# Transformer layers in fp32 on one core: all engines' instructions of the second stage in another order, with TensorE's waits split from its matmuls

## The edit

All five engines get another order of their pieces in a body, and `HOLD` gets other banks. The body of TensorE is cut at another point, so that `k3`, `mean` and `q3` stand at the head of the next body. TensorE's waits become calls of their own (`take` for the bank, `..._due` for the operands) ahead of the matmuls. Four of them stand earlier than the matmuls that they serve: the bank of `up1` ahead of the `score2` matmuls, bank and weights of `v0` ahead of `turn1`, the bank of `k2` ahead of `weigh3`, bank and operands of `norm2` ahead of `score1`. A finished step is stored in body b+2 and no longer at the head of body b+3. Three bodies, and no longer four, are unrolled ahead of the loops. SyncE loads `xs` ahead of the second pair of projection weights. The arithmetic stays the same. TensorE's order after the change, in words of `HOLD`:

The diff, cut to its core:

```diff
@@ -1107,7 +1107,6 @@
         END = STEPS - 1
         y = tab[:, :, :, :, :].rearrange("p a b c n -> p (a b c) n")
         x1 = [t[:, :, :, :].rearrange("p a b n -> p (a b) n") for t in (sq, m1)]
-        Y_BANK = (0, 1, 4, 5)
 
...
@@ -1127,12 +1126,12 @@
 
 
         HOLD = [
-            ("var", 2, 3), ("turn0", 1, 0), ("v3", 1, 2), ("weigh0", 1, 4), ("norm3", 1, 0), ("gate1", 2, 7),
-            ("gate0", 2, 2), ("score2", 1, 4), ("q0", 0, 0), ("k0", 0, 4), ("up1", 2, 3), ("turn1", 1, 6),
-            ("v0", 0, 2), ("weigh1", 1, 6), ("norm0", 0, 4), ("k1", 0, 0), ("q1", 0, 4), ("score3", 1, 6),
-            ("v1", 0, 2), ("turn2", 1, 6), ("up0", 2, 2), ("weigh2", 1, 6), ("norm1", 0, 0), ("score0", 0, 2),
-            ("out", 2, 6), ("turn3", 1, 4), ("q2", 0, 0), ("weigh3", 1, 4), ("k2", 0, 6), ("wo", 1, 3),
-            ("score1", 0, 0), ("norm2", 0, 6), ("mean", 1, 3), ("q3", 0, 4), ("v2", 0, 2), ("k3", 0, 6),
+            ("k3", 1, 6), ("mean", 2, 4), ("q3", 1, 0), ("var", 2, 2), ("v3", 1, 4), ("turn0", 1, 2),
+            ("norm3", 1, 6), ("weigh0", 1, 4), ("gate0", 2, 2), ("gate1", 2, 6), ("score2", 1, 4), ("up1", 2, 7),
+            ("q0", 0, 0), ("k0", 0, 4), ("turn1", 1, 6), ("v0", 0, 2), ("weigh1", 1, 6), ("norm0", 0, 4),
+            ("score3", 1, 0), ("v1", 0, 4), ("k1", 0, 2), ("q1", 0, 4), ("turn2", 1, 6), ("up0", 2, 0),
+            ("weigh2", 1, 6), ("norm1", 0, 4), ("score0", 0, 2), ("out", 2, 5), ("turn3", 1, 6), ("q2", 0, 0),
+            ("weigh3", 1, 2), ("k2", 0, 6), ("wo", 1, 2), ("score1", 0, 0), ("norm2", 0, 6), ("v2", 0, 4),
         ]
         PLACE = {name: i for i, (name, _, _) in enumerate(HOLD)}
...
@@ -1148,6 +1147,10 @@
         def banks(name):
             first = HOLD[PLACE[name]][2]
             return range(first, first + (1 if name in ONE else 2))
+
+
+        HELD_LAST = {c: max((back, i) for i, (name, back, _) in enumerate(HOLD) if c in banks(name)) for c in range(8)}
+        Y_BANK = [c for c in range(8) if HELD_LAST[c] < (HOLD[PLACE["var"]][1], PLACE["var"])]
...
@@ -1267,51 +1270,54 @@
                     load_tables(l)
                 if live(b, 0):
                     load_projections(b, l, k == 0, (0, 1))
-                if live(b, 3):
-                    store(b - 3)
-                if live(b, 2):
-                    load_w2(b - 2, l, k == 2)
                 if live(b, 1):
                     rotated(b - 1, 2)
                 if live(b, 0):
+                    load_xs(b)
+                if live(b, 1):
+                    rolled(b - 1, 1)
+                if live(b, 1):
+                    rotated(b - 1, 3)
+                if live(b, 0):
+                    rotated(b, 0)
+                if live(b, 1):
+                    load_wo(b - 1, l, k == 1)
+                if live(b, 0):
                     load_projections(b, l, k == 0, (2, 3))
-                if live(b, 0):
-                    load_xs(b)
-                if live(b, 1):
-                    rolled(b - 1, 1)
-                if live(b, 1):
-                    rotated(b - 1, 3)
-                if live(b, 0):
-                    rotated(b, 0)
+                if live(b, 1):
+                    load_w2(b - 1, l, k == 1)
                 if live(b, 0):
                     rotated(b, 1)
                 if live(b, 1):
                     load_vectors(b - 1, l, k == 1)
                 if live(b, 0):
+                    rolled(b, 0)
+                if live(b, 0):
                     load_xr(b)
-                if live(b, 0):
-                    rolled(b, 0)
+                if live(b, 2) and not is_body(b, END + 2):
+                    store(b - 2)
                 if live(b, 1):
                     load_w1(b - 1, l, k == 1)
-                if live(b, 0):
-                    load_wo(b, l, k == 0)
...
-            body(STEPS, DEPTH, 0)
-            sp.wait_ge(s_sqs, at(END, 3))
-            sp.dma_start(rows(0, 4), tokens(x1d, 0, 4)).then_inc(x1_in, 16)
-            for which in range(2):
-                sp.wait_ge(s_nf[which], at(END, 3))
-            sp.dma_start(rows(4, 8), tokens(x1d, 4, 8)).then_inc(x1_in, 16)
-            body(STEPS + 1, DEPTH, 1)
...
+            for b in range(STEPS, STEPS + 2):
+                body(b, DEPTH, b - STEPS)
+                if b == END + 1:
...
@@ -1337,20 +1343,60 @@
                         i -= 1
                 return bank(name)
 
+
+
+            def due(s, value):
+                pe.wait_ge(s, value)
+                pe.sem_inc(held["pe"], 1)
+
+            def weights_due(n, g):
+                due(wg_in[g], 16 * n + 16)
+
+            def inputs_due(n):
+                due(xs_in, 32 * n + 32)
+
+            def squares_due(n, g):
+                due(s_sqs, at(n, g))
...
             def project(n, g, which, out):
-                pe.wait_ge(wg_in[g], 16 * n + 16)
-                pe.sem_inc(held["pe"], 1)
-                if g == 0:
-                    pe.wait_ge(xs_in, 32 * n + 32)
-                    pe.sem_inc(held["pe"], 1)
                 for half in range(2):
                     c = which * 2 * P + half * P
                     mm = pe.matmul(out[:, half, :], wg[:, g, c:c + P], xs[:, 0:SEQ], start=True, stop=True)
                 mm.then_inc(s_proj[which], 1)
 
             def norms(n, g, out):
-                pe.wait_ge(s_sqs, at(n, g))
-                pe.sem_inc(held["pe"], 1)
                 for which in range(2):
                     mm = pe.matmul(out[:, which, :], ones4[:, :], sqs[:, which, :], start=True, stop=True)
                 mm.then_inc(s_norm, 1)
...
@@ -1358,9 +1404,6 @@
 
             def scores(n, g, part, out):
                 p = g % 2
-                if part == 0:
-                    pe.wait_ge(q_in[p], 128 * at(n, g // 2, 2))
-                    pe.sem_inc(held["pe"], 1)
...
@@ -1410,11 +1443,6 @@
 
             def values(n, i, out):
                 half, part = i // 2, i % 2
-                if part == 0:
-                    pe.wait_ge(wg_in[2 * half], 16 * n + 16)
-                    pe.sem_inc(held["pe"], 1)
-                    pe.wait_ge(wg_in[2 * half + 1], 16 * n + 16)
-                    pe.sem_inc(held["pe"], 1)
                 for j in range(2):
...
+                    values_due(b - 1, 0)
+                    weigh(b - 1, 0, 0, bank("weigh0"))
                 if live(b, 1):
                     weigh(b - 1, 0, 1, bank("weigh0"))
-                if live(b, 1):
-                    norms(b - 1, 3, take("norm3", b))
...
                         turn_back(r, y[:, r, :])
-                if live(b, 1):
-                    scores(b - 1, 2, 0, take("score2", b))
+                if live(b, 2):
+                    take("up1", b)
+                if live(b, 1):
+                    take("score2", b)
+                    rotated_due(b - 1, 2)
+                    scores(b - 1, 2, 0, bank("score2"))
                 if live(b, 1):
                     scores(b - 1, 2, 1, bank("score2"))
-                if live(b, 0):
-                    project(b, 0, 0, take("q0", b))
-                if live(b, 0):
-                    project(b, 0, 1, take("k0", b))
                 if live(b, 2):
-                    ups(b - 2, 1, take("up1", b))
...
+                    take("v0", b)
+                    weights_due(b, 1)
+                if live(b, 1):
+                    take("turn1", b)
+                    probabilities_due(b - 1, 1)
+                    turn(b - 1, 1, bank("turn1"))
+                if live(b, 0):
+                    values(b, 0, bank("v0"))
+                if live(b, 1):
+                    take("weigh1", b)
+                    turned_due(b - 1, 1)
...
-                    ups(b - 2, 0, take("up0", b))
-                if live(b, 1):
-                    weigh(b - 1, 2, 0, take("weigh2", b))
+                    take("up0", b)
+                    ups(b - 2, 0, bank("up0"))
+                if live(b, 1):
+                    take("weigh2", b)
+                    turned_due(b - 1, 2)
+                    values_due(b - 1, 1)
+                    weigh(b - 1, 2, 0, bank("weigh2"))
...
+                    probabilities_due(b - 1, 3)
+                    turn(b - 1, 3, bank("turn3"))
+                if live(b, 0):
+                    take("q2", b)
+                    weights_due(b, 2)
+                    project(b, 2, 0, bank("q2"))
+                if live(b, 0):
+                    take("k2", b)
+                if live(b, 1):
+                    take("weigh3", b)
+                    turned_due(b - 1, 3)
+                    weigh(b - 1, 3, 0, bank("weigh3"))
                 if live(b, 1):
                     weigh(b - 1, 3, 1, bank("weigh3"))
...
+                if live(b, 0):
+                    take("norm2", b)
+                    squares_due(b, 2)
+                if live(b, 0):
+                    take("score1", b)
+                    rotated_due(b, 1)
+                    scores(b, 1, 0, bank("score1"))
+                if live(b, 0):
```

(185 more changed lines are left out.)

165 lines of the change are left out of this document (64 added, 101 removed).

## The computation

```python
def attn_layer(x, Wqkv, qs, ksc, Wo):            # 16 heads of 64
    q, k, v = heads(x @ Wqkv)
    q = l2norm(q) * qs; k = l2norm(k) * ksc
    q = q * cos * scale + rotate_half(q) * sin * scale
    k = k * cos / scale + rotate_half(k) * sin / scale
    out = local_attention(q, k, v)               # window 32 and the one before, softmax
    return out @ Wo

def ffn_layer(x, g, bln, W1, b1, W2, b2):
    xn = layernorm(x) * g + bln
    a, gate = split(xn @ W1 + b1)
    return a * gelu(gate) @ W2 + b2

for i in range(6):
    x = attn_layer(shift_tokens(x), ...) + x
    x = ffn_layer(shift_tokens(x), ...) + x
```

## The kernel as it stood

| | before |
|---|---|
| median of 3 runs | 4906.16 us (4898.71 to 4911.63) |
| profiled execution | 4903.19 us, span 4901.4 us |
| busy: TensorE matmul, its weight loads | 4101.4 us (84%), 2147.2 us (44%) |
| busy: VectorE, ScalarE, GpSimd | 4055.3 us (83%), 2979.9 us (61%), 3517.2 us (72%) |
| mean granted clock of TensorE | 0.852 |
| TensorE, share of the chain that ended last | 61% |

### One profiled run, no edit

How to read it: one execution, slowest core, us unless ns; L and a number is a source line. 1 busy time by engine, 2 the same in 40 slices (tenths; PEclk the granted TensorE clock), 3 DMA queues, 4 the chain that set the end, 5 groups by cost and what they waited for, 6 DMA issues and landing times.

```text
span 4901.4 us, 154523 instructions
## 1 busy us (share of the span) xinstructions
PE 4101.4 (84%) x60260; PEld 2147.2 (44%) x60260; DVE 4055.3 (83%) x7132; ACT 2979.9 (61%) x4240; POOL 3517.2 (72%) x1655
## 2 busy tenths in 40 slices
PE   3666666666656999999998999899998999899997
PEld 1232233233223555555554555455554555455554
DVE  6999999999955888888887888788887888788885
ACT  5999999999963554455544554454454445444552
POOL 4999899999975766667666666666666666666663
PEclk9655555555558999999999999999999999999999
DMA  0000000000004544445444544454444444444444
GB/s 14 3 5 9 6 9 5 5 9 5 3 7 102 121 110 104 107 116 118 107 100 106 116 111 100 104 118 110 99 105 118 106 100 105 120 108 97 110 111 107
DMA packets 230497, 381.82 MB, mean 78 GB/s; under 512 B 38112, under 2 KB 59232, under 8 KB 229728
## 3 DMA queue, kind: packets, MB, share of 16 engines
q1 hardware_dynamic: 229856, 372.57, 32.3%
HBM read 51.57 MB, written 18.61 MB: 14 GB/s over the span
## 4 chain that ended last, share of the span: by engine, by line
PE 61%; issue 4%; SPq 2%; DVE 1%; ACT 1%; DMA 1%; POOL 0%; DVEq 0%; POOLq 0%; ACTq 0%
PE pb L1348 15%; PE pb L1404 8%; PE pb L1355 7%; PE pb L1430 7%; PE pb L1420 7%; PE pb L1371 5%; PE pb L1445 5%; PE pb L1470 3%; PE pb L1383 3%; ACT v L1620 1%; PE pb L1436 1%; SPq L1227 1%; PE pb L1441 1%; DMA xs<-hist 1%; DVE tab L1844 0%
## 5 line engine op out<-in xcount | busy, mean ns | idle before, releaser
L734 POOL TENSOR_TENSOR W<-W 128x1280 f32<-128x1280 f32 x416 | 955.0, 2319 | 141.6 <-ACT W L585 139.8
L585 ACT ACTIVATE W<-S,lam 128x512 f32<-128x512 f32 (+3 forms) x2048 | 951.9, 553 | 84.4 <-DVE lam L878 73.0
L1749 POOL TENSOR_TENSOR m<-m 128x1024 f32<-128x1024 f32 x384 | 902.8, 2363 | 67.8 <-DVE m L1857 67.6
L849 DVE BATCH_NORM_STATS2 stats<-W 128x6 f32<-128x512 f32 (+3 forms) x2048 | 832.4, 478 | 58.1 <-POOL W L734 56.9
L1755 POOL TENSOR_TENSOR sm<-sm,mx 128x1024 f32<-128x1024 f32 x192 | 451.7, 2353 | 512.5 <-DVE mx L1871 512.5
L1348 PE MATMUL pb<-xs,wg 128*128 128x512 f32 x1536 | 765.7, 634 | 47.5 <-DMA xs<-hist 33.2
L1602 ACT ACTIVATE lnn<-pb,cst 128x1024 f32<-128x1024 f32 x192 | 213.9, 1114 | 804.5 <-PE pb L1355 804.5
L1880 DVE SCALAR_TENSOR_TENSOR nf<-rn,m 128x1024 f32<-128x1024 f32 x384 | 616.6, 1637 | 90.7 <-ACT rn L1611 75.8
L1597 ACT ACTIVATE sq<-pb 128x1024 f32<-128x1024 f32 x384 | 381.9, 1021 | 496.1 <-PE pb L1348 496.1
L1745 POOL TENSOR_TENSOR sqs<-sq 128x1024 f32<-128x1024 f32 x192 | 456.9, 2380 | 221.7 <-ACT sq L1597 221.7
L1760 POOL TENSOR_TENSOR pr<-pr,rsum 128x1024 f32<-128x1024 f32 x192 | 407.5, 2122 | 288.8 <-DVE rsum L1893 288.6
(11 more groups left out here) (123 smaller groups left out, 7111.2 us busy)
## 6 DMA issues: line engine op xcount, KB each, us to landing
qkn<-nf SPq DMA_DIRECT2D x1536, 128.0 KB, 2.4
vr<-v SPq DMA_DIRECT2D x96, 768.0 KB, 5.9
vr<-v SPq DMA_DIRECT2D x96, 192.0 KB, 5.5
xr<-hist SPq DMA_DIRECT2D x48, 256.0 KB, 2.9
hist<-xo SPq DMA_DIRECT2D x47, 256.0 KB, 3.8
wg<-wqkv SPq DMA_DIRECT2D x24, 384.0 KB, 3.8
xs<-hist SPq DMA_DIRECT2D x48, 128.0 KB
vr<-v SPq DMA_DIRECT2D x96, 64.0 KB, 6.2
```

Source lines behind the costliest of these rows:

```text
L585: ins = nc.scalar.activation(W[:, p, h, c], S[:, j % 2, h, c], ACT.Abs_reciprocal_sqrt, bias=lam[:, j, i:i + 1])
L734: nc.gpsimd.tensor_tensor(W[:, p, h, :], W[:, p, h, :], W[:, p, h, :], ALU.mult).then_inc(s_wp[p], 1)
L849: ins = nc.vector.bn_stats(out=stats[:, p, h * NBLK + u, :], in_=W[:, p, h, UOFF[u]:UOFF[u] + UNIT[u]])
L1749: nc.gpsimd.tensor_tensor(m1[:, which, :, :], m1[:, which, :, :], m2[:, which, ::-1, :], ALU.add)\
```

## A guess before measuring

TensorE was taken to bound the second stage, busy 64.42 of 67.97 us in a regular body. From 4906 us, 40 for regular bodies and 40 for layer boundaries came off, giving 4826 us, range 4760 to 4895.

## Timing with the edit

The edit saved 1.8% of the run time.

| | before | after |
|---|---|---|
| median | 4908.75 us (4898.71 to 4911.63, 4 runs) | 4819.85 us (4813.77 to 4822.59, 4 runs) |
| ratio | | 0.9821, 95% interval 0.9803 to 0.9838 |
| profiled execution, its span | 4903.19, 4901.4 us | 4821.14, 4819.4 us |
| mean granted clock of TensorE | 0.852 | 0.861 |

The page of the changed kernel, busy time of each engine: TensorE did as many matmuls as before in 14 us less, so the gain is mostly idle time that went.

The account below looks back on a forecast made before the run.

Parts of the forecast that it names:

- 40 + 40 = 80 us: Forecast gain in the second stage: 40 us over 43 regular bodies and 40 us at five layer boundaries.
- TensorE bounds the second stage, and only its idle, stretched matmuls and the layer boundaries can be won: Second stage, regular body of 67.97 us: TensorE busy 64.42, so 3.5 us idle, stretched matmuls and boundary costs can be won.
- The 1.02 us wait for ScalarE's emptied bank will go: Regular body, ahead of up0: taking its bank from score3, which VectorE empties, should remove the 1.02 us wait.
- Early waits ahead of small matmuls bring perhaps 0.5 us a body: Regular body: waits set ahead of turn1, weigh3 and score1, whose short matmuls can cover them, for perhaps 0.5 us.
- Of the unexplained stall in weigh3 a fifth goes, 0.3 us: Regular body, middle of the weigh3 matmuls: of 1.75 us unexplained idle, which may move with the code, 0.3 goes.
- Another order makes waits of its own, so I take half: Regular bodies: new waits between TensorE and VectorE, so of 77 us (1.8 a body, 43 bodies) only 40 was counted.
- The halved term, 40 us: Regular bodies: 1.8 us a body over 43 bodies, 77 us, of which half, 40 us, was counted.
- xs sooner and up1 ahead of q0 give back 8 of 17 us, idle and clock, at each of five boundaries: Layer boundary: some 10 us idle and up to 7 for the clock; about 8 back, at five boundaries 40 us.

Follow-up runs that it names:

- The two moves of SyncE alone: Kernel before with only xs loaded ahead of the second pair of projection weights and the first rolled values ahead of xr; 4931.59 us, ratio 1.0058.

## Review

### Why the sum came out although its terms were off

The main cause of 4820 us where there were 4909: two gains of like size, mostly in TensorE's idle time. In 40 regular bodies the body fell from 68.16 to 66.90 us (50 us in all), above all because a stall of 1.3 us in the middle of the `weigh3` matmuls went (52.9 us over 1700 to 4700 us before, 1.2 after). At the last four changes of layer the body fell from 84.75 to 71.42 us (53 us): 8.6 us of each were idle time, and 4.8 were matmuls that took less time, since the granted clock stood at 1.2 GHz for 3.4 us of such a body and no longer for 15.4. The start and the end of the second stage gave 22 us back. The forecast had 40 + 40 = 80 us, the traces have 50 + 53 - 22 = 81: that these agree so closely is luck.

- "TensorE bounds the second stage, and only its idle, stretched matmuls and the layer boundaries can be won": right. The idle of a regular body went from 3.0 to 1.9 us in the mean, and TensorE's 60260 matmuls took 4087.5 us where they took 4101.4.
- "The 1.02 us wait for ScalarE's emptied bank will go": the wait went, but it was over-sized. 1.02 us is the copy's length in the chain; TensorE itself idled 0.5 us for it (21.2 us in 42 waits). Some 0.7 us a body of short stalls ahead of the value and the query and key projections went as well (28.9 us over 1700 to 4700 us), which had no term of their own in the sum.
- "Early waits ahead of small matmuls bring perhaps 0.5 us a body": wrong, they bring nothing. With the four waits put back beside their own matmuls the kernel took 4821.33 us against 4819.85, the regular body 66.92 against 66.90.
- "Of the unexplained stall in weigh3 a fifth goes, 0.3 us": wrong, it went whole, and it is the largest single piece. It is the wait for a page of TensorE's instructions. With nothing changed but the slot in a page at which TensorE's loop begins, from 0 to 128, the changed kernel took 5125.28 us and had 1.2 us a body of stall in `weigh3` again, and 2.8 us in `score1` just behind the loop's head. The kernel before, moved from slot 0 to 208, lost the stall in `weigh3`, got three others at or near the head, and took 5050.01 us. In all of these the next matmul began 1.4 to 2.0 us after the page had landed. Two things met at the border in `weigh3`: the page's packet started only about half a microsecond before the matmuls at hand ran out, and the small matmuls left could not cover the 2.45 us that pass from the start of the packet until a matmul of the page runs. At the eight other borders of the same body, which stand in small matmuls or transposes too, the packet had started 3.2 to 6.5 us before, in the mean of each, and nothing was lost. Why one packet starts so late is open. The Trainium skill, in Runtime: NRT & Kernel Launch, section Instruction fetch mechanics, says that instructions are refilled in 16 KiB blocks of 256 while the current ones run, at a cost "mostly hidden", and that a taken branch to a block not at hand forces a fetch. Here ten 16 KB packets a body agree with the first, and the stall right behind the jump at slot 208 fits the last; the cost was hidden at eight of the nine borders before, and not at the ninth.
- "Another order makes waits of its own, so I take half": right in kind. New in each regular body are 0.45 us of `turn1` for up1's gate, 0.4 and 0.3 in the scores for VectorE and for a transfer, 0.25 for GpSimd's sum of squares. The halved term, 40 us, stands against 50 measured because a wait too large, a term that does not exist and a stall counted too small offset each other. This term came out near for partly wrong reasons.
- "xs sooner and up1 ahead of q0 give back 8 of 17 us, idle and clock, at each of five boundaries": right in mechanism, too small in size. Each of the last four gave 13.3, 8.6 of idle and 4.8 of clock; the first (71.71 us before, 71.24 after) had nothing to give, which I had not looked at. The two moves of SyncE alone, put into the kernel before, took 6.8 us from a boundary; undone in the changed kernel they cost 2.1 (and gave 7.0 back in the first body). Putting up1 back behind q0 and k0 costs 4.55 us at a boundary, with a wait of 4.9 us of the first norms where the changed kernel has 2.2. What the rest of a boundary's gain owes to the other engines' order was not isolated.
- Not in the sum at all: 11 us later at the first `mean`, 11 us longer from the last one to the end. At the end the new banks leave one bank free for the seven final groups of transposes, where four were used before, so that each waits for VectorE's addition of the one before, and these transposes wait 4.7 us for their data; with a second bank free (up1 moved to another one) this stretch took 28.4 us and not 37.7. At the start the first projection began at about the same time (1493.4 and 1491.4 us); behind it the changed kernel's TensorE idled 7 us longer until the first `mean`, with one wait of 11.5 us of the scores for VectorE's product. Which move of the order makes that wait was not isolated.

What stays open: whether the old order could have had the same regular body with a better place of its borders alone. The one other slot tried removed the stall in `weigh3` and brought worse ones at and near the loop's head.

### What to carry to other kernels

Where a loop's body is many instruction pages long, look in the chain for idle put down to nothing that sits at the same matmul in every body; if a page's packet precedes it by about two and a half microseconds, it is an instruction page that came late. Try the loop's slot before tuning any wait, and compare whole kernels, since a slot that cures one border can spoil others: both slots tried here made the kernel slower. Long matmuls around the border may cover the page; the changed kernel fits that, but no run tested it alone. Then keep in mind that every edit of the order, even of another engine's, can bring or take such a stall: two transfers moved alone made boundaries 6.8 us shorter and the kernel 27 us slower. At a change of weights, put first in each queue what the slowest following chain needs (here the gate that frees VectorE for its tables), and price the start and the end of the pipeline as well as its period.

### What the runs showed of the hardware

- In the stalls at an instruction page, the next matmul started 2.2 to 2.9 us after the page's packet began in the changed kernel with its loop at slot 128, and 2.3 to 2.7 us in `weigh3` of the kernel before; the packet itself took 1.06 to 1.21 us in the mean, and 1.4 us passed from its landing to the first matmul.
- Where the packet had started well before, a border cost nothing, even amid small matmuls: at eight borders of the kernel before the means were 3.2 to 6.5 us, the least single value 2.6 (29 bodies).
- The place of TensorE's loop in its pages alone moved this kernel by 305 us (4819.85 to 5125.28), with 2.8 us a body at the border 128 instructions behind the loop's head. In the kernel before at slot 208 the stalls of 1.3 to 1.4 us a body stood at the head itself and 304 and 560 instructions behind it, and the border 48 instructions behind it cost nothing.
- A transfer order that touches no TensorE instruction can bring such a stall: 1.69 us in the body shown, in `score1`, in some 20 bodies, after two moves in SyncE's list.
- Behind a stall of 3.69 us the granted clock was at 0.50 (1.2 GHz), and four projections took 3.21 us where the next four took 1.88.
